# Depthwise convolutions in tiles of two by two outputs, router products inside the projection's PSUM group, loops unrolled, one centre tap on another engine

**Profiler page.** How to read it: one execution, slowest core, us unless ns; L and a number is a source line. 1 busy time by engine, 2 the same in 40 slices (tenths; PEclk the granted TensorE clock), 3 DMA queues, 4 the chain that set the end, 5 groups by cost and what they waited for, 6 DMA issues and landing times.

```text
span 1900.2 us, 30171 instructions
## 1 busy us (share of the span) xinstructions
PE 1808.1 (95%) x9636; PEld 747.5 (39%) x9636; DVE 1492.6 (79%) x1348; ACT 1569.8 (83%) x1634; POOL 1288.0 (68%) x948
## 2 busy tenths in 40 slices
PE   4799999999999999999999999999999999999998
PEld 1243433433434434334433344333343343444443
DVE  0787788788778877787887788778878878878886
ACT  4888888888888887888888888888888888888884
POOL 1667676777667677676766766767677667767774
PEclk9899999999999999999999999999999999999999
DMA  7365665655646655556646566465565565565454
GB/s 264 120 223 176 230 208 194 226 194 204 230 169 217 225 204 199 207 208 233 204 167 232 204 207 238 164 228 205 191 232 193 202 234 200 173 226 186 152 202 152
DMA packets 133935, 385.95 MB, mean 203 GB/s; under 512 B 14864, under 2 KB 14864, under 8 KB 125584
## 3 DMA queue, kind: packets, MB, share of 16 engines
q1 hardware_dynamic: 133776, 383.94, 58.1%
HBM read 182.55 MB, written 67.11 MB: 131 GB/s over the span
## 4 chain that ended last, share of the span: by engine, by line
PE 91%; DMA 2%; issue 2%; ACT 2%; DVE 2%; SPq 0%; ACTq 0%; DVEq 0%
PE mm L815 23%; PE mm L870 23%; PE mm L883 22%; PE mm L829 17%; PE mm L852 6%; DMA h2s<-sconv_out 1%; DVE out_d L754 1%; DMA x_sum<-x 1%; DVE acc L744 1%; ACT sconv_out L649 1%; DMA sel<-experts 0%; ACT x_sum L557 0%; ACT prod L609 0%; ACT h_rows L589 0%; ACT h L589 0%
## 5 line engine op out<-in xcount | busy, mean ns | idle before, releaser
L441 POOL TENSOR_TENSOR part_sum<-part_sum,prod 128x1008 f32<-128x1008 f32 (+3 forms) x512 | 1189.8, 2324 | 478.4 <-ACT prod L609 461.2
L744 DVE SCALAR_TENSOR_TENSOR acc<-h,sel,acc 128x1008 f32<-128x1008 f32 (+3 forms) x1024 | 1251.3, 1259 | 38.5 <-ACT acc L619 25.8
L609 ACT ACTIVATE prod<-h,sel 128x1008 f32<-128x1008 f32 (+3 forms) x512 | 561.9, 1122 | 4.4 <-POOL part_sum L441 4.4
L815 PE MATMUL mm<-x_d,sel 128*128 128x512 f32 x1024 | 466.8, 599 | 22.6 <-DVE out_d L754 18.3
L870 PE MATMUL mm<-h,proj_w 128*128 128x512 f32 x1024 | 450.0, 592 | 0.4 <-DVE x_d L767 0.4
L815 PEld LDWEIGHTS mm<-x_d,sel 128*128 128x128 f32 x1024 | 193.9, 191 | 266.9 <-issue 171.2
L870 PEld LDWEIGHTS mm<-h,proj_w 128*128 128x128 f32 x1024 | 193.4, 190 | 246.7 <-issue 218.8
L589 ACT ACTIVATE h<-mm,sel 128x1024 f32<-128x1024 f32 x192 | 230.6, 1201 | 68.6 <-PE mm L815 67.9
L883 PE MATMUL mm<-out_s,pw_s 128*128 128x512 f32 x512 | 247.1, 605 | 0.8 <-ACT sconv_out L649 0.8
L883 PE MATMUL mm<-out_d,pw_s 128*128 128x512 f32 x512 | 240.6, 592 | 0.0
L754 DVE SCALAR_TENSOR_TENSOR out_d<-x_d,gate_sum,mm 128x1024 f32<-128x1024 f32 x64 | 81.9, 1280 | 156.4 <-PE mm L870 156.4
(11 more groups left out here) (60 smaller groups left out, 750.2 us busy)
## 6 DMA issues: line engine op xcount, KB each, us to landing
x_slot<-xs SPq DMA_DIRECT2D x64, 1024.0 KB, 5.2
h_slot<-h_rows SPq DMA_DIRECT2D x256, 256.0 KB, 6.1
x_sum<-x SPq DMA_DIRECT2D x64, 512.0 KB, 5.8
x_d<-x SPq DMA_DIRECT2D x64, 512.0 KB, 6.0
h2s<-sconv_out SPq DMA_DIRECT2D x128, 256.0 KB, 4.3
h<-conv_out SPq DMA_DIRECT2D x128, 256.0 KB, 3.8
x_res<-x SPq DMA_DIRECT2D x64, 512.0 KB, 7.0
out<-x_res SPq DMA_DIRECT2D x64, 512.0 KB, 4.2
```

The lines of the kernel that those rows point to most:

```text
L441: nc.gpsimd.tensor_tensor(total, total, prod[:, (n - 1) % PRODS, rows, x0:x1], ALU.add).then_inc(pool_add, 1)
L609: nc.scalar.activation(dst[:, r0 - ROWS * c:r1 - ROWS * c, x0:x1], h[:, POOL_BLOCK, r0 + dy:r1 + dy, x0 + dx:x1 + dx], ACT.Copy, scale=wei ...
L744: nc.vector.scalar_tensor_tensor(dst, src, w, dst, ALU.mult, ALU.add).then_inc(dve_tap[b], 1)
L815: mmul = nc.tensor.matmul(ps[:, HALF * n:HALF * (n + 1)], weights(par, b // 2, X_EXP + P * (b % 2), P), x_d[:, par, ROWS * c + ROWS // 2 * ...
```

**Starting point.**

| | us |
|---|---|
| median of 3 runs | 1901.19 (1898.72 to 1902.95) |
| the profiled execution, its own time | 1901.98 |
| its span in the profile | 1900.2 |
| busy: TensorE matmuls / ScalarE / VectorE / GpSimd | 1808.1 / 1569.8 / 1492.6 / 1288.0 |
| chain of work that ended last: TensorE's share | 91% |
| convolution records on TensorE (line 829), shared branch and expert | 3072 and 3072 |
| DMA packets and bytes | 133,935 and 385.95 MB |

**Reference program.**

```python
h = silu(dwconv3(x_s, sw_dw) * sbn1_s + sbn1_b)          # 3 x 3, one filter per channel
out_s = silu(conv1x1(h, sw_pw) * sbn2_s + sbn2_b)
g = silu(mean(x_d, (2, 3)) @ rw1.T + rb1)
probs = softmax(g @ rw2.T + rb2)                         # the two largest are the gates
def expert(...):
    h = silu(conv1x1(x_d, we) * s1 + b1)                 # 128 -> 256 channels
    h = silu(dwconv3(h, wd) * s2 + b2)
    return conv1x1(h, wp) * s3 + b3 + x_d                # 256 -> 128 channels
out_d = sum over experts of gate * expert(x_d)
out = conv1x1(concat(out_s, out_d), pw) * bn_s + bn_b + x
```

**Change tried.** A small convolution product now yields a patch of two rows by two columns: slots hold even and odd columns apart, the tiles have 8 groups in two rounds, and two products of 256 columns on shifted slots take the place of three of up to 512. The results come out with the rows of each parity together, so the projection and the shared pointwise product are done and evicted in halves by row parity. The router and logit products write into the projection's PSUM buffer ahead of it and take no turn of their own; their results are read before the projection overwrites that half. The loops over eight steps are unrolled. The centre tap of block 1 goes from ScalarE to VectorE. The orders of all five engines are new. Cut to its core:

```diff
--- before.py
+++ after.py
...
-TROWS, TGROUPS, TCH, SLOTS = 2, 4, 16, 4
+
+
+TROWS, TGROUPS, TCH, SLOTS = 2, 8, 8, 4
+TCOLS = 4
+ROUNDS = TGROUPS // TCOLS
+PARTS = TROWS * ROUNDS
 PAIRS = ROWS // 2
 IMG_PAIRS = H // 2
-PADS = 2
+CPAIRS = W // 2
+SLOT_W = CPAIRS + 1
+PLANE = (IMG_PAIRS + 1) * SLOT_W
+QUARTER = PX // 4
...
-CONV_LEN = TGROUPS * 3 * 32
...
+CONV_LEN = TGROUPS * 2 * 32
...
-PE_ORDER = (("spw", -2), ("expand", 1, 1), ("expand", 2, 1), ("proj", -2), ("router", 9), ("expand", 3, 2),
...
+PE_ORDER = (("expand", 0, 2), ("final", 0, -1), ("expand", 3, 3), ("sconv", 1), ("final", 1, -1), ("expand", 2, 3),
+            ("conv", 1), ("router", 9), ("logit", 8), ("proj", 0), ("expand", 1, 3), ("spw", 0))
+ACT_ORDER = (("expert", 1, 2), ("prod", 1, 3), ("expand", 0, 4), ("prod", 2, 3), ("prod", 3, 3), ("expand", 3, 5),
...
+AHEAD = {"router": 9, "logit": 8}
+CENTERS = (0,)
...
-        x_slot = sb("x_slot", [TGROUPS, PAIRS, W])
+        x_slot = sb("x_slot", [TGROUPS, PAIRS, SLOT_W])
-        h_rows = sb("h_rows", [2 * IMG_PAIRS + 2 * PADS, W])
-        h_slot = sb("h_slot", [TGROUPS, PAIRS, W])
+        h_rows = sb("h_rows", [2, 2 * (PLANE + 1)])
+        h_slot = sb("h_slot", [TGROUPS, PAIRS, SLOT_W])
...
-        def run(eng, order, step):
-
-            start, first, laps, end = span_of(order)
-            for k in range(start, first):
-                step(k, None)
-            with eng.Fori(0, laps) as lap:
-                for k in range(first, first + PAIR):
-                    step(k, lap)
-            for k in range(first + PAIR * laps, end):
-                step(k, None)
...
+        def run(order, step):
+            lags = [item[-1] for item in order]
+            for k in range(-max(lags), STEPS - min(lags)):
+                step(k)
...
+        def by_parity(t):
+
+            return t.rearrange("p (m o x) -> p o m x", o=2, x=W)
+
+        def natural(t, o):
+
+            return t.rearrange("p (o q m x) -> p o m x q", o=2, q=2, m=PAIRS)[:, o]
...
-                odd = IMG_PAIRS + PADS
-                for r, row in enumerate((odd - 1, 0, odd, 1)):
-                    row += PAIRS * c
-                    sp.dma_start(h_slot[r::SLOTS].rearrange("p g m x -> p g (m x)"),
-                                 h_rows[:, row:row + PAIRS, :].rearrange("p m x -> p (m x)")
...
+                for r in range(SLOTS):
+                    first = (PAIRS * c + r // 2) * SLOT_W
+                    for q in range(2):
+                        at = PLANE * q + first
+                        sp.dma_start(h_slot[2 * r + q::2 * SLOTS].rearrange("p g m x -> p g (m x)"),
+                                     h_rows[:, 1 - r % 2, at:at + PAIRS * SLOT_W]).then_inc(hslot_in, 16)
+
+            def unshuffle(src, dst, part, s):
+                sp.dma_start(dst[part::PARTS].rearrange("p (o x) -> p o x", o=4), src[:, part, :]).then_inc(s, 16)
...
+                if b < PE_BLOCK:
+                    nc.scalar.activation(h[:, b, ROWS * c:ROWS * (c + 1), :].rearrange("p y w -> p (y w)"), src, ACT.Silu,
+                                         bias=bias, scale=scale).then_inc(act_h[b], 1)
+                    return
+                for o in range(2):
+                    place = h_rows[:, o].rearrange("p (q x) -> p q x", q=2)[:, :, 0:PLANE]
+                    place = place.rearrange("p q (m x) -> p m q x", x=SLOT_W)
+                    nc.scalar.activation(place[:, PAIRS * c + o:PAIRS * (c + 1) + o, :, 0:CPAIRS],
+                                         src.rearrange("p (m o x q) -> p o m q x", o=2, q=2, x=CPAIRS)[:, o], ACT.Silu,
+                                         bias=bias, scale=scale).then_inc(act_h[b], 1)
...
+                if t == 0:
+                    dve.wait_ge(act_h[b], k + 1)
+                    if k >= 1:
+                        dve.wait_ge(act_h2[b], k)
+                    nc.vector.tensor_scalar(dst, src, w, None, ALU.mult).then_inc(dve_tap[b], 1)
...
+                src = mm[plan[("proj", k)][0]][:, HALF * half:HALF * (half + 1)].rearrange("p (m w) -> p m w", w=W)
+                nc.vector.scalar_tensor_tensor(by_parity(out_d[:])[:, half],
+                                               x_d[:, par, ROWS * c + half:ROWS * (c + 1):2, :], gate_sum[:, par, :], src,
                                                ALU.mult, ALU.add).then_inc(dve_outd, 1)
...
-                for t, dx in enumerate((0, -1, 1)):
-                    x0, x1 = max(0, -dx), W - max(0, dx)
-                    for g in range(TGROUPS):
-                        for j in range(TROWS):
-                            rows = slice(64 * j, 64 * (j + 1))
-                            dst = ps[32 * g:32 * (g + 1), HALF * j:HALF * (j + 1)].rearrange("p (m x) -> p m x", x=W)
-                            mmul = nc.tensor.matmul(dst[:, :, x0:x1], w[rows, 32 * (3 * g + dx + 1):32 * (3 * g + dx + 2)],
-                                                    slots[rows, g, :, x0 + dx:x1 + dx], start=(t == 0), stop=(t == 2),
-                                                    tile_position=(64 * j, 32 * g))
+                for u in range(ROUNDS):
+                    for d in range(2):
+                        for gc in range(TCOLS):
+                            for j in range(TROWS):
+                                rows, g = slice(64 * j, 64 * (j + 1)), TCOLS * u + gc
+                                at = QUARTER * (ROUNDS * j + u)
+                                mmul = nc.tensor.matmul(ps[32 * gc:32 * (gc + 1), at:at + QUARTER],
+                                                        w[rows, 32 * (2 * g + d):32 * (2 * g + d + 1)],
+                                                        slots[rows, g, :, d:d + CPAIRS], start=(d == 0), stop=(d == 1),
...
+                guests = [(name, k + ahead) for name, ahead in AHEAD.items() if last_chunk(k + ahead) and k + ahead < STEPS]
+                for name, last in guests:
+                    if name == "router":
+                        router(last)
...
+                        logits(last)
...
+                for half in (1, 0):
+                    if half == 0:
+                        for guest_of in guests:
+                            pe.wait_ge(*drain[guest_of[0]](guest_of[1]))
+                    cols = slice(HALF * half, HALF * (half + 1))
+                    for b in range(BLOCKS):
                         if b == PE_BLOCK:
...
+                            pe.wait_ge(h2n_in, 16 * PARTS * (k + 1))
+                        else:
+                            pe.wait_ge(act_h2[b], k + 1)
+                        src = by_parity(h2[:, b])[:, half]
+                        if b == PE_BLOCK:
+                            src = natural(h2[:, b], half)
...
+                    mmul.then_inc(pe_proj, 1)
...
```

More of the change, by code:

```diff
@@ L86 @@
[L86 to L97, removed]
@@ L114, in last_chunk, with guest @@
     return k % CHUNKS == CHUNKS - 1
[L117 to L121, removed]
+def guest(name, k):
+    return k >= AHEAD[name]
 def plan_psum():
     order = [("bias", 0)]
-    start, _, _, end = span_of(PE_ORDER)
+    lags = [item[-1] for item in PE_ORDER]
+    start, end = -max(lags), STEPS - min(lags)
     for k in range(start, end):
         for *name, lag in PE_ORDER:
-            if 0 <= k + lag < STEPS and (name[0] not in ("router", "logit") or last_chunk(k + lag)):
+            if 0 <= k + lag < STEPS and (name[0] not in AHEAD or last_chunk(k + lag) and not guest(name[0], k + lag)):
                 order.append((*name, k + lag))
@@ L224, in moe_conv_kernel @@
[L224 to L254, removed]
@@ L256, in image @@
-        def image(k, lap):
-            i = k // CHUNKS
-            return i if lap is None else i + 2 * lap
-        def run(eng, order, step):
-            start, first, laps, end = span_of(order)
-            for k in range(start, first):
-                step(k, None)
-            with eng.Fori(0, laps) as lap:
-                for k in range(first, first + PAIR):
-                    step(k, lap)
-            for k in range(first + PAIR * laps, end):
-                step(k, None)
-        def present(k, lap):
-            return lap is not None or 0 <= k < STEPS
+        xd_in = [[sem(f"xd_in{p}{c}") for c in range(CHUNKS)] for p in range(2)]
@@ new lines, in moe_conv_kernel @@
+        xsum_in = [sem(f"xsum_in{s}") for s in range(2)]
+        xres_in = [sem(f"xres_in{s}") for s in range(2)]
+        xslot_in = sem("xslot_in")
+        hslot_in = sem("hslot_in")
+        h2n_in = sem("h2n_in")
+        h2sn_in = sem("h2sn_in")
+        sel_in = [sem(f"sel_in{p}") for p in range(2)]
+        st_d = [[sem(f"st_d{p}{c}") for c in range(CHUNKS)] for p in range(2)]
+        st_s = [sem(f"st_s{s}") for s in range(2)]
+        pe_expand = [sem(f"pe_expand{b}") for b in range(BLOCKS)]
@@ new lines, in moe_conv_kernel @@
+        pe_conv = sem("pe_conv")
+        pe_sconv = sem("pe_sconv")
+        pe_spw = sem("pe_spw")
+        pe_proj = sem("pe_proj")
```

(189 more changed lines are left out.)

389 lines of the change are left out of this document (174 added, 215 removed).

**Estimate beforehand.** The prediction took TensorE to bound the kernel, busy 1808.1 of 1900.2 us. It summed 1901 - 105 (convolutions) - 14 (gap behind the logits) = 1782 us, range 1735 to 1840 us.

**After the run.** The kernel now needs 4.0% less time.

The kernel after the change takes 1823.66 us (1823.31 to 1824.11) against 1900.22 us before, medians of four runs each; the ratio is 0.960, interval 0.958 to 0.961.

What follows compares the result with a forecast made beforehand.

Steps and rivals of the forecast that it cites:

- The convolutions' gain: On TensorE, each depthwise convolution falls from 2.78 to 1.85 us, twice a step, 64 steps: 119 us, taken as 105 us.
- an allowance: In the convolutions' term, some fixed cost per record, for which 119 us was taken as 105 us.
- The gaps behind the router's products: On TensorE, the 1.56 us gap behind the logits mostly goes; 16 times, at most 25 us, counted as 14.
- Waits and loop ends: Possible TensorE waits beside busy ScalarE and VectorE, and the vanished loop ends, both unpriced, were let cancel.
- ScalarE and VectorE have slack for what is added: ScalarE ends near 1590 us, VectorE near 1580, beside about 1700 of TensorE; a 256-element activation takes about 556 ns.
- The rival: On the DMA side, about 65,500 more packets keep their present time, share 87%, kernel near 1930 us; slower given 0.07.

**Why the forecast of 1782 us had the direction and missed 42 us.**

The kernel became 76.6 us faster because TensorE's stream of matmuls is its period, and the change shortened that stream and took out the waits in it. It gained less than forecast because the same change made other products on that stream slower. From the starts in the timelines, over 64 steps and the 14 images whose router groups lie in the steady part:

| part | us |
|---|---|
| two convolutions a step, 5.26 to 3.78 us | -95 |
| projection 6.86 to 7.41 us and shared pointwise 1.71 to 2.15 us | +63 |
| other products of the step | +5 |
| router's turns, 3.58 to 0.62 us an image beyond four plain steps | -41 |
| loops (measured alone on the kernel before) | -15 |
| draining: last projection to the end, 18.4 to 23.8 us | +5 |
| sum (measured: -77) | -78 |

The sum counts 64 like steps and leaves out the start (the first projection came at 84.24 us before, at 81.68 with the old loops unrolled, at 78.38 after) and the last three steps, which gained nothing (66.7 and 68.9 us); these nearly cancel. The new orders of the engines were not run by themselves. Of the parts, the forecast counted the convolutions (105 us) and 14 us of the router's gaps. It left out 73 us of cost, 63 of it in the two products that became slower, and 42 us of gain: 27 at the router's turns and 15 at the loops. Without that uncounted gain the kernel would have ended near 1866 us (an estimate, 1823.66 + 42), so that it came this near to the forecast was in part luck.

- *The convolutions' gain, forecast at 105 us.* Right. By records per array tile the forecast had 119 us and took 14 off as an allowance; the step shows 95. The 119 came from the record durations, 2.78 us a convolution, which overlap with what follows: start to start it was 2.57 and 2.69 us. That it reaches the end undiminished is shown: with a third product for every output (the first one added once more), which restores the old number of columns, the kernel took 1931.42 us, 107.8 us more, and a convolution 2.75 instead of 1.89 us.
- *What was left out: the layout that the small patches leave behind.* The forecast priced the evictions and the packets that the new layout adds and not how TensorE reads it. Rows of the convolved channels now hold even and odd columns 256 elements apart, and the projection and the pointwise product take them alternately. Eight records a step, four in each of the two, then take 0.54 instead of 0.43 us, which is 0.88 of the 0.99 us that the two rose by. With those two products reading consecutive elements instead (their pixels in another order) the step fell from 27.37 to 26.49 us and the kernel took 1783.75 us. So the read costs 56 us of TensorE, 40 us of it in the time: this is the main cause of the gap to the forecast. The Trainium skill, SBUF — State Buffer, in the section on the DMA port swizzle, says that consecutive accesses within a 16-byte line run at full bandwidth and that each crossing to a new line pays. The trace agrees with this, with 0.54 against 0.43 us a record where every element lies on another line than the one before; only this one distance was run, so that lines are the reason is not shown here.
- *The gaps behind the router's products, forecast at 14 us.* Right in kind, mis-sized: only the gap behind the logits was counted, and there is one behind the router's products too (1.43 us in the trace). Together they were worth 41 us, by the step lengths of the two kernels. That such turns cost time is shown, their price is not: with the turns put back in the new kernel it took 1907.44 us, 83.8 us more, with longer gaps than the old kernel had and, behind 16 of them, a lower clock.
- *Waits and loop ends, which were let cancel.* They don't: no new waits came, TensorE being busy 400 of 400 us in the steady part, and the loops were worth 14.7 us, measured by unrolling the old kernel alone.
- *ScalarE and VectorE have slack for what is added.* Right: 1569 and 1592 us (1590 and 1580 forecast), and a 256-element eviction took the forecast 556 ns. But slack in the sum says nothing of a single eviction. With the moved centre tap back on ScalarE, ahead of an eviction that TensorE waits for, the kernel took 1875.85 us; with that eviction and those of two other products moved ahead of other work, 1827.2 us. Against that last run the tap's move is worth 3.5 us, so the move as such was not what the gain needed.
- *The rival, packets that each keep their time and a kernel near 1930 us.* It did not come: packets rose by 73,728 (65,500 forecast), but the mean time of one fell from 0.132 to 0.094 us.

The Trainium skill, Trainium Kernel Development and Optimization, in Performance Expectations, calls matmul busy time a bad metric for the distance to roofline. This case is an example of another kind than the pipelining that the page gives as the reason: TensorE's busy share rose from 95 to 97%, and 56 us of that time was reading in a poor order.

**What to carry to other kernels.**

When a product is made cheaper by letting it write another layout, price every later reader of that layout, on the bottleneck engine first. On a bottleneck with two buffers in turn, a group of 0.3 us costs the eviction that it fails to hide, several times its own length (gaps of 1.4 to 2.0 us here); let it share a neighbour's buffer. And before moving work to relieve an engine with slack, try it behind the evictions that the bottleneck waits for.

**What was not expected of the hardware.**

- With the router's turns put back in the new kernel, gaps of 1.9 to 2.0 us on TensorE had a second price: in the projection right behind 16 of the 28 the granted clock was 0.81 to 0.82 in the mean, between the levels of 1.2 and 2.4 GHz, and it took 9.1 instead of 7.4 us; in the stretches on either side of one of them it was 1.00. Behind the other 12 gaps it stayed at 1.00. The length of the gap does not decide: 1.9 us was followed by the lower clock in 9 of 14 cases, 2.0 us in 7 of 14. What decides was not found.
- At the end of a lap of eight steps TensorE was held for 1.6 to 2.7 us in four of six cases; unrolling the old kernel took that away and shortened the router's steps by 0.2 to 0.3 us, 14.7 us in all.
- One VectorE operation on 8 elements (the comparison of ranks) took 1531 ns in the mean after, 274 ns before, with the same shapes. In 14 of its 16 executions after, it took 1.6 to 1.7 us and ended within 0.04 us of the end of a GpSimd sum that had started earlier (one ran from 1601.96 to 1603.59 us, the sum beside it to 1603.57). So it appears to wait for GpSimd, but no run tried it. TensorE, busy 400 of 400 us, did not wait for it.
